# Last stage of a four-layer sequence model: shift folded into scaled weights, centring by product, one reciprocal on ScalarE, and tanh and exponentials of the second attention in pairs

### What does this kernel compute?

```python
x = layernorm(x + L0_attn(x))    # linear recurrence along the sequence
x = layernorm(x + L0_ffn(x))     # 6 layers of windowed attention and gelu feed-forward
x = layernorm(x + L1_attn(x))    # 16 heads of 64, keys of the whole sequence (512 tokens)
x = layernorm(x + L1_ffn(x))

# L1_attn, the second attention (q and k normalised per head)
sim = jnp.einsum('bhid,bhjd->bhij', q, k)
sim = jnp.tanh(sim / 50.0) * 50.0 * 64 ** -0.5
out = jnp.einsum('bhij,bhjd->bhid', softmax(sim), v) @ Wo

# L1_ffn
x_prev = x shifted by one token, zeros first
xr = mu_r * x + (1 - mu_r) * x_prev
xk = mu_k * x + (1 - mu_k) * x_prev
out = sigmoid(xr @ W_r) * (square(relu(xk @ W_k)) @ W_v)

def layernorm(x, eps=1e-05):
    return (x - mean(x)) / sqrt(var(x) + eps)
```

### What was edited?

In the second attention ScalarE now takes tanh of parts u and u + 1 and then the exponentials of both, with u even; before, tanh of a part alternated with the exponential of the part before it. The reciprocal of the last pair's totals moves from VectorE to ScalarE, as a logarithm and an exponential with scale -1. In the last stage a layer norm's mean is no longer subtracted on VectorE: TensorE multiplies by a centring matrix (identity minus 1/128), ScalarE squares the result and VectorE normalises it from PSUM. VectorE makes four copies of W_k and W_r ahead of the attention, their rows scaled by mu and by 1 - mu, and one of W_v scaled by 0.5; each mixed product becomes two that add up in PSUM, over the normalised tokens and over the same tokens one column earlier. The gated values are added to the tokens in the second centring product, which is now two products into one bank.

```diff
+        last_w = key_squares[:, :, :].rearrange("p g (k n) -> p (g k) n", n=P)
...
@@ -548,7 +549,7 @@
                     for quarter in quarters:
                         if quarter == 0:
                             pe.wait_ge(S["tanh_done"], PARTS - 1)
-                            claim("s0", S["rtot_done"], PAIRS)
+                            claim("s0", S["total_logged"], 1)
                         pe.wait_ge(S["e_done"], PARTS - TILES + quarter + 1)
                         for z in range(2):
                             last = nc.tensor.matmul(bank["s0"][E * z:E * z + E, 0:QUERIES], ones[:, :], weights1[:, quarter, z, :],
...
@@ -589,34 +590,59 @@
                 def final():
-                    last_w = lambda k: tail[:, DEPTH % 2, PAIRS * C + k * C:PAIRS * C + (k + 1) * C]
-                    def step(name, lhs, rhs, ready, read, done):
-                        pe.wait_ge(*ready)
+                    def center(h):
+                        part = half_columns(0, h)
+                        pe.wait_ge(S["c_mixed"], h + 1)
+                        f = claim(("f1", "o")[h], S["c_normed"], h + 1)
+                        nc.tensor.matmul(f[:, 0:part.stop - part.start], center_w[:, :], L["c_mix"][:, part], start=True, stop=True).then_inc(S["ln_mean"], 1)
+                    def variance(k, h):
+                        n, part = 2 * TILES + 2 * k + h + 1, half_columns(k, h)
+                        pe.wait_ge(S["ln_sq"], n)
+                        f = claim((("g0", "g2"), ("f1", "o"))[k][h], S["ln_logged"], n)
+                        nc.tensor.matmul(f[:, 0:part.stop - part.start], mean_w[:, :], L["c_sq"][:, part], start=True, stop=True).then_inc(S["ln_var"], 1)
+                    def mixed_step(name, which, h, read):
+                        part = half_columns(1, h)
+                        pe.wait_ge(S["c_normed"], h + 1)
+                        if h == 0:
+                            pe.wait_ge(S["shift_done"], 6)
                         f = claim(name, *read)
-                        nc.tensor.matmul(f[:, 0:rhs.shape[-1]], lhs, rhs, start=True, stop=True).then_inc(S[done], 1)
...
-                    both(mean, 0)
-                    both(variance, 0)
+                        nc.tensor.matmul(f[:, 0:P], last_w[:, 2 * which, :], L["c_x"][:, part.start + 1:part.stop + 1], start=True, stop=False)
+                        nc.tensor.matmul(f[:, 0:P], last_w[:, 2 * which + 1, :], L["c_x"][:, part], start=False, stop=True).then_inc(S["f_mm"], 1)
+                    def value_step(h):
+                        part = half_columns(1, h)
+                        pe.wait_ge(S["kk_done"], 1 + 2 * h + 1)
+                        f = claim(("f1", "o")[h], S["y_done"], 1 + h)
+                        nc.tensor.matmul(f[:, 0:P], last_w[:, 4, :], L["kk"][:, part], start=True, stop=True).then_inc(S["f_mm"], 1)
+                    def center_now(h):
+                        part = half_columns(1, h)
+                        f = claim(("g0", "g2")[h], S["c_normed"], 3 + h)
+                        nc.tensor.matmul(f[:, 0:P], center_w[:, :], L["c_x"][:, part.start + 1:part.stop + 1], start=True, stop=False)
+                    def center_gated(h):
+                        pe.wait_ge(S["y_done"], 1 + h)
+                        nc.tensor.matmul(bank[("g0", "g2")[h]][:, 0:P], center_w[:, :], L["y2"][:, half_columns(1, h)], start=False, stop=True).then_inc(S["ln_mean"], 1)
+                    center(0)
+                    center(1)
+                    variance(0, 0)
+                    variance(0, 1)
                     for h in range(2):
-                        step(("g1", "s0")[h], last_w(1), L["x_k"][:, half_columns(1, h)], (S["shift_done"], 4 * h + 4), (S["kk_done"], 2 * h + 1), "f_mm")
-                        step(("f0", "s1")[h], last_w(0), L["x_r"][:, half_columns(1, h)], (S["shift_done"], 4 * h + 5), (S["gate1_done"], h + 1), "f_mm")
-                    for h in range(2):
-                        step(("f1", "o")[h], last_w(2), L["kk"][:, half_columns(1, h)], (S["kk_done"], 2 * h + 2), (S["y_done"], h + 1), "f_mm")
-                    both(mean, 1)
-                    both(variance, 1)
+                        mixed_step(("g1", "s0")[h], 1, h, (S["kk_done"], 1 + 2 * h))
+                        mixed_step(("f0", "s1")[h], 0, h, (S["gate1_done"], 1 + h))
+                    center_now(0)
+                    value_step(0)
+                    center_now(1)
+                    value_step(1)
+                    center_gated(0)
+                    center_gated(1)
+                    variance(1, 0)
+                    variance(1, 1)
...
@@ -832,13 +858,18 @@
                         nc.scalar.activation(weights1[:, u % 4, :, :], weights1[:, u % 4, :, :], ACT.Exp, scale=SOFTCLAMP * E ** -0.5).then_inc(S["e_done"], 1)
-                    for u in range(PARTS + 1):
-                        if u < PARTS:
-                            clamp(u)
-                        if u:
-                            exponents1(u - 1)
+                    for u in range(0, PARTS, 2):
+                        clamp(u)
+                        clamp(u + 1)
+                        exponents1(u)
+                        exponents1(u + 1)
                 def final():
+                    def square(k, h):
+                        part = half_columns(k, h)
+                        act.wait_ge(S["ln_mean"], 2 * TILES + 2 * k + h + 1)
+                        nc.scalar.activation(L["c_sq"][:, part], bank[(("f1", "o"), ("g0", "g2"))[k][h]][:, 0:part.stop - part.start], ACT.Square).then_inc(S["ln_sq"], 1)
                     def deviation(k, h):
                         n = 2 * TILES + 2 * k + h + 1
                         part = L["c_rstd"][:, half_columns(k, h)]
@@ -846,6 +877,14 @@
                         inverse_root(part, bank[(("g0", "g2"), ("f1", "o"))[k][h]][:, 0:part.shape[-1]], EPS_LN, (S["ln_logged"], n), S["ln_rstd"])
                     table(LOG_EXP)
+                    r = L[f"r_total{(PAIRS - 1) % 2}"]
+                    act.wait_ge(S["tot_done"], PAIRS)
+                    act.wait_ge(S["o1_kept"], PAIRS - 2)
+                    nc.scalar.activation(r, bank["s0"][:, 0:QUERIES], ACT.Ln).then_inc(S["total_logged"], 1)
+                    act.wait_ge(S["total_logged"], 1)
+                    nc.scalar.activation(r, r, ACT.Exp, scale=-1.0).then_inc(S["total_logged"], 1)
+                    square(0, 0)
+                    square(0, 1)
                     deviation(0, 0)
                     deviation(0, 1)
                     table(TANH_EXP)
...
+                    square(1, 0)
+                    square(1, 1)
...
@@ -1133,77 +1174,65 @@
                             dve.wait_ge(weighed[1], SLOTS)
                         nc.vector.tensor_tensor(q1T[j], bank[("g0", "g1", "g2", "o")[j % 4]][:, 0:QUERIES], q_norm[j % 4], ALU.mult).then_inc(S["n_kept"], 1)
+                def scale_last_weights():
+                    dve.wait_ge(S["gamma_done"], 3)
+                    dve.wait_ge(S["n_norm2"], 2 * TILES)
+                    dve.wait_ge(D["last"], 16 * TAIL_PIECES)
+                    src = lambda k: tail[:, DEPTH % 2, PAIRS * C + k * C:PAIRS * C + (k + 1) * C]
+                    for k in range(2):
+                        nc.vector.tensor_scalar(last_w[:, 2 * k, :], src(k), col(COL_L1 + 1 + k), None, ALU.mult).then_inc(S["shift_done"], 1)
+                        nc.vector.tensor_scalar(last_w[:, 2 * k + 1, :], src(k), rest[:, k:k + 1], None, ALU.mult).then_inc(S["shift_done"], 1)
+                    nc.vector.tensor_scalar(last_w[:, 4, :], src(2), 0.5, None, ALU.mult).then_inc(S["shift_done"], 1)
                 def attention1():
                     for pair in range(PAIRS):
-                        dve.wait_ge(S["tot_done"], pair + 1)
                         r = L[f"r_total{pair % 2}"]
-                        nc.vector.reciprocal(r, bank["f1" if pair < PAIRS - 1 else "s0"][:, 0:QUERIES]).then_inc(S["rtot_done"], 1)
-                        dve.wait_ge(S["rtot_done"], pair + 1)
+                        if pair < PAIRS - 1:
+                            dve.wait_ge(S["tot_done"], pair + 1)
+                            nc.vector.reciprocal(r, bank["f1"][:, 0:QUERIES]).then_inc(S["rtot_done"], 1)
+                            dve.wait_ge(S["rtot_done"], pair + 1)
+                        else:
+                            dve.wait_ge(S["total_logged"], 2)
                         dve.wait_ge(S["s_weighed"], TILES * pair + TILES)
                         nc.vector.tensor_tensor(o1T[:, pair, :], bank[("o", "g2")[pair % 2]][:, 0:QUERIES], r, ALU.mult).then_inc(S["o1_kept"], 1)
                 def final():
-                    def center(k, h):
-                        n, part = 2 * TILES + 2 * k + h + 1, half_columns(k, h)
-                        mix, cen, sq = (L[x][:, part] for x in ("c_mix", "c_cent", "c_sq"))
-                        dve.wait_ge(S["ln_mean"], n)
```

(78 more changed lines are left out.)

### Where does the old version spend its time?

One profiled execution on the slowest core, in us unless ns is written; L12 is line 12 of the kernel. 1 busy time (PEld: TensorE's weight loads), 2 busy tenths in 40 slices (PEclk: granted clock), 3 DMA queues, 4 the chain that ended last, 5 costly groups with the idle time before them and its releaser, 6 DMA issues.

```text
span 553.8 us, 18923 instructions; the slowest of 8 cores (548.4 to 553.8 us)
## 1 busy us (share of the span) xinstructions
PE 496.4 (90%) x7428; PEld 402.5 (73%) x7428; DVE 423.9 (77%) x734; ACT 421.1 (76%) x868; POOL 319.6 (58%) x300
## 2 busy tenths in 40 slices
PE   4478999999999999999899989989998898679985
PEld 1246888888889888888789988879887754434444
DVE  3579899999999999999899989998995442214345
ACT  2345798888888898888888879878885776486754
POOL 5577689656966768755876748965650000365520
PEclk9979999999999999999999999999998999799996
DMA  7935422355324334433245533445331000000000
GB/s 168 244 112 128 115 64 58 106 136 107 104 75 130 105 97 120 116 107 104 69 116 146 121 91 70 106 123 135 91 80 40 2 2 0 0 2 1 0 1 9
DMA packets 28278, 47.07 MB, mean 85 GB/s; under 512 B 5152, under 2 KB 7072, under 8 KB 28192
## 3 DMA queue, kind: packets, MB, share of 16 engines
q1 hardware_dynamic: 28192, 45.87, 32.4%
HBM read 20.29 MB, written 0.13 MB: 37 GB/s over the span
## 4 chain that ended last, share of the span: by engine, by line
PE 72%; DVE 10%; issue 7%; ACT 7%; DMA 2%; SPq 1%; POOL 0%; DVEq 0%; ACTq 0%
PE ps_f L413 8%; PE ps_s L395 7%; PE ps_f L436 6%; PE ps_gg L403 5%; PE ps_s L373 4%; PE ps_gg L345 4%; PE ps_gg L346 4%; PE ps_gg L347 3%; DVE products L988 3%; PE ps_o L353 3%; PE ps_gg L353 3%; PE ps_f L449 3%; PE ps_gg L383 3%; PE ps_o L345 2%; DMA raw<-in_wqkv 2%
## 5 line engine op out<-in xcount | busy, mean ns | idle before, releaser
L1298 POOL TENSOR_TENSOR qk<-qk,rnorm 128x512 f32<-128x512 f32 x96 | 98.5, 1045 | 96.6 <-ACT rnorm L717 96.6
L1292 POOL TENSOR_TENSOR qk<-products 128x512 f32<-128x512 f32 x96 | 122.0, 1282 | 10.4 <-DVE products L988 10.3
L988 DVE TENSOR_TENSOR products<-ps_gg,table 128x1024 f32<-128x1024 f32 x72 | 85.5, 1215 | 0.0
L666 ACT ACT_TABLE_LOAD x53 | 68.0, 1283 | 1.7 <-PEq L1417 0.7
L994 DVE TENSOR_REDUCE norm<-square 128x8 f32<-128x512 f32 x96 | 65.0, 678 | 0.7
L1272 POOL TENSOR_TENSOR w_split<-raw,w_split 128x512 fp32r<-128x512 f32 x36 | 46.3, 1296 | 13.6 <-ACT w_split L690 13.6
L708 ACT ACTIVATE square<-ps_gg 128x512 f32<-128x512 f32 x72 | 43.0, 597 | 7.5 <-PE ps_gg L347 7.1
L1320 POOL TENSOR_SCALAR kT<-kT,gamma 128x257 f32<-128x257 f32 x8 | 9.2, 1156 | 66.9 <-ACT kT L810 66.9
L413 PE MATMUL ps_f<-oT,tail 128*128 128x128 f32 x384 | 47.4, 277 | 0.0
L395 PE MATMUL ps_s<-v_block,pT 128*32 128x128 f32 x1536 | 47.1, 274 | 0.1
L345 PE MATMUL ps_gg<-w_split,xs_high 128*128 128x512 f32 x96 | 43.0, 448 | 4.5 <-DVE products L988 4.1
(11 more groups left out here) (208 smaller groups left out, 1250.9 us busy)
## 6 DMA issues: line engine op xcount, KB each, us to landing
v_block<-v SPq DMA_DIRECT2D x144, 128.0 KB, 2.4
raw<-in_wqkv SPq DMA_DIRECT2D x42, 256.0 KB, 4.4
tail<-in_tail SPq DMA_DIRECT2D x24, 272.0 KB, 5.3
v_block<-v SPq DMA_DIRECT2D x84, 64.0 KB, 2.0
v_block<-v_block SPq DMA_DIRECT2D x2, 512.0 KB, 10.7
qks<-in_qks SPq DMA_DIRECT2D x6, 128.0 KB, 5.6
tail<-in_last SPq DMA_DIRECT2D x4, 176.0 KB, 3.1
rope<-in_rope SPq DMA_DIRECT2D x1, 512.0 KB, 7.9
```

The costliest lines, as they stand in the source:

```text
L666: nc.scalar.preload_act_table_set(name)
L988: nc.vector.tensor_tensor(products[:, c, :, :].rearrange("p k (h e) -> p k h e", e=E), heads(bank_of[c]).unsqueeze(1).to_broadcast([P, 2, ...
L1292: nc.gpsimd.tensor_tensor(split(qk[:, c, :]), split(products[:, c, 0, :]), split(products[:, c, 1, :])[:, :, ::-1, :], ALU.add).then_inc(a ...
L1298: nc.gpsimd.tensor_tensor(part, part, rnorm[:, s % 2, c, :].unsqueeze(2).to_broadcast([P, 8, E]), ALU.mult).then_inc(scaled[c], 1)
```

### What were the times without the change?

| what | value |
|---|---|
| median of 3 runs | 555.96 us (554.51 to 556.99) |
| profiled execution | 555.54 us |
| span of its slowest core (cores 548.4 to 553.8) | 553.8 us |
| PE busy | 496.4 us, 90% |
| DVE busy | 423.9 us, 77% |
| ACT busy | 421.1 us, 76% |
| POOL busy | 319.6 us, 58% |
| from 495 to 554 us: tanh (L828), exponential (L833) | x27, x28; 0.59 to 0.60 and 0.63 us each |
| from 495 to 554 us: GpSimd's sums (L1311) | x19, mean 1.15 us |
| from 495 to 554 us: reciprocals (L1140) | x8, 1.77 us each |

### What did the forecast say?

The second attention, where TensorE and ScalarE wait for each other in turn, was taken to bound the kernel until about 45 us before the end. 556.0 - 6.9 (turns) - 1.3 (last stage) = 547.8 us, range 545.0 to 551.2.

### Faster or slower?

Run time went down by 1.6%.

The changed kernel took 547.3 us, median of 4 runs (546.19 to 547.91), against 556.29 us before on the same chip: ratio 0.9841, 95% interval 0.9812 to 0.987, so 9.0 us less. The predicted 547.8 us was 0.5 us off. The profiled execution took 547.06 us; its slowest core, core 3, has a span of 545.3 us, against 553.8 us.

The account below looks back on a forecast made before the run.

Parts of the forecast that it names:

- The turns: Second attention: both tanh before both exponentials lets TensorE's sums run under the tanh; sixteen turns at some 0.43 us, 6.9 us.
- GpSimd's sums: Second attention: they need under 4 us of a pair that takes 5.1, so they should not bind.
- The last reciprocal: End of second attention: 1.77 us on the path becomes a 0.48 us logarithm and an exponential no longer; 0.8 us go.
- The rest of the last stage: Last stage: savings against six added products; about 1 us gained in all, reciprocal included, entered in the sum as 1.3 us.
- the token shift: Last stage: the shift's four VectorE operations go, of which 0.8 us stood on the path.
- two centrings: Ahead of the gates and at the very end: product and ScalarE's square replace two VectorE operations, about 0.3 us less each.
- the added products queued ahead of the value product: Last stage: four mixed, two centring products added; 4 to 5 cost 2.4 to 3 us at half clock, under 1 at full.
- TensorE's clock: Last stage: taken as fallen to half by then; the gain assumed the first added products still run at full clock.
- The price of a product at half clock: Last stage: each product on TensorE takes 1.22 / 2 = 0.6 us at half clock.

### Why the total was right and the last stage was not

The main cause of the 9.0 us is the order of tanh and exponential on ScalarE in the second attention. The old kernel with that order alone took 549.21 us (ratio 0.9877, interval 0.9835 to 0.9919), 6.7 us less, and its attention, from the first tanh to the last pair's totals, shrank from 47.62 to 41.34 us, 6.3 us. The changed kernel with the old order put back took 552.77 us, 5.5 us more than with the new one, and its attention was 47.6 us again.

The rewritten last stage gave another 3.5 us in the profiles: 14.37 to 10.85 us from the last pair's totals to the last VectorE operation. In the kernel's time this part is less well resolved: it was 3.8 us with the old order in the attention (556.55 to 552.77 us) and 1.9 us on top of the new one (549.21 to 547.3 us).

- **The turns.** A turn is two of the attention's 32 parts. I said that TensorE waited for an exponential that stood behind a tanh, and that with both tanh first each of sixteen turns would lose 0.43 us, 6.9 us in all. The mechanism holds and the size nearly: turns went from 3.57 and 2.51 us to 3.15 and 2.09 us, 0.42 us each. ScalarE has no wait left in the short turn and 1.02 us, from 1.44, in the long one, and the chain of waits through these turns is TensorE alone, without GpSimd's sums. The sum comes to 6.3 us, because the first turn grew: the third tanh now waits for four operations instead of three, 2.01 us against 1.50 us.
- **The last reciprocal.** I gave 0.8 us for a logarithm and an exponential on ScalarE in place of 1.77 us on VectorE. With the reciprocal alone put back the stage took 0.94 us more (11.79 against 10.85 us). Right.
- **The rest of the last stage.** This is the step that failed. I forecast a gain of 1.3 us for the whole stage: savings of 2.2 us (0.8 the reciprocal, 0.8 the token shift, 0.3 for each of two centrings) against the added products queued ahead of the value product, 2.4 to 3 us at half clock or under 1 us at full clock. It gained 3.5 us. The text took TensorE's clock as at half, but at half clock its terms add up to a loss of 0.2 to 0.8 us; the 1.3 us fit the full clock alone. And the clock had no term but this price: what a full clock gives to the work that was there already was put at nothing. The savings ahead of the mixed products came out as said, 0.93 us for the reciprocal, 0.34 for the first centring and 0.78 for the shift. Behind the first mixed product, where I expected a loss, the stage became 1.46 us shorter (7.33 to 5.87 us). The clock was full on all eight cores of the changed kernel's profile, and that is 1.05 us of it. The other 0.4 us are what the second centring and the gated sum on TensorE save, less the cost of the queue; these were not separated.
- **What the queue cost.** Its price at full clock was near the forecast, but by another way. The value product started 0.75 us after its operand was ready, and that wait is not on the chain. The chain runs through all eight mixed products, 0.22 us apart, so the four added ones stand for some 0.9 us of it (an estimate from that distance); then come the gate on ScalarE and a load of ScalarE's table of 1.28 us, and only behind it the squares of the second centring, at 540.79 us on core 3.
- **Why the clock stayed.** Before, it fell between 3.3 and 6.6 us into the stage on every core, after sparse work in which TensorE waited on chains of small VectorE and ScalarE operations. With ten meaningless products put into those waits of the unchanged stage, it stayed full through most or all of it and the stage took 13.32 us instead of 14.37 us: this is where the 1.05 us come from. With the shift alone put back on VectorE the clock fell on all eight cores (stage 12.2 to 12.4 us), with the reciprocal alone put back on two of eight (13.4 us there, 11.8 us elsewhere). So what TensorE does in the sparse stretch decides it; how much is due to the shorter stretch, to the length of the last wait in it and to the denser products that follow, these runs don't separate. It isn't safe: with the old order in the attention and this same stage it fell on one core of eight, which then took 12.5 us. The Trainium skill (TensorE: Matmul & The Clock Gate, Part 1: The HAM clock gate) says that the clock gate follows how busy the engine was recently, and that its monitor runs free of the kernel's start. By that rule, the same stage falls early on one core and late or never on another, and the traces agree: in the kernel before it fell 6.6 us into the stage on core 0 and 3.3 us on core 2.
- **The price of a product at half clock.** I used a duration, 0.6 us. Products in a row overlap; what one adds to the queue is the distance between starts, 0.43 us at half and 0.22 us at full clock. With the clock down during the mixed products, the changed stage took 12.5 us (the core that lost it), still 1.9 us less than the old one.

That the total came out within 0.5 us (547.8 us forecast, 547.3 us measured) is in part luck, as the misses cancel: 0.6 us too much for the turns, 2.2 us too little for the stage, and a loss that the forecast did not have, 1.5 us of the attention's gain on the profile's slowest core, to a half clock in the first turns (42.88 against 41.33 us on five others).

### What carries over to other kernels?

Where two engines wait for each other in turn, ask which result the other engine's next instruction in order needs, and have it made before the turn begins; the gain is read off the idle time that the first engine shows at the head of each turn. Price a queued product by the distance between starts, not by its duration. Follow the queue's cost along the chain that ended last: here it did not run through the product that stood waiting, but through ScalarE's gate and its table load. At a tail of small dependent operations, look at the granted clock before pricing TensorE's work at either level, and give the clock a term of its own for the work that is there already: work moved onto TensorE may hold the clock, and here ten constant products in its waits did the same without delaying the first product behind them (7.03 us into the stage with them and without). The traces showed the 1.05 us that the clock gave and the 2.5 us between the two last stages; medians of four runs resolved neither.

### What did the runs show of the hardware beyond what was expected?

- Ten unread 128x128x128 products in TensorE's waits took 1.05 us off a stage of 14.37 us, on seven of eight cores within 0.02 us of each other.
- The old stage lost the clock although TensorE never sat idle for long: on all eight cores its longest wait in this stage ahead of the fall was 1.27 us. On core 6 the clock fell at 543.66, and of the windows of 1 us ahead of that TensorE was busy for 0.55, 0.51 and 0.72 us; first the row of the timeline with the longest wait, then the windows:

```profile
539.42 0.70 PE L564 MATMUL ps_f<-tail 128*128 128x257 f32 x2 [1.27 <-DVE tail L1143]
```

```profile
540.00:541.00 1.00, 0.55 (x4) 0.43 (x4) 0.49 (x2) 0.00 (x0) 0.00 (x0) 1.00 0.00 0
541.00:542.00 1.00, 0.51 (x5) 0.32 (x3) 0.83 (x4) 0.00 (x0) 0.00 (x0) 1.00 0.00 0
542.00:543.00 1.00, 0.72 (x4) 0.36 (x3) 0.45 (x2) 0.67 (x2) 0.00 (x0) 1.00 0.00 0
543.00:544.00 1.00, 0.03 (x1) 0.00 (x0) 0.92 (x4) 0.89 (x4) 0.00 (x0) 0.83 0.00 0
```
